# Attention across 16 heads per token: scores and P times V cut into smaller tiles of TensorE

**Profiler page.** How to read it: one execution, slowest core, us unless ns; L and a number is a source line. 1 busy time by engine, 2 the same in 40 slices (tenths; PEclk the granted TensorE clock), 3 DMA queues, 4 the chain that set the end, 5 groups by cost and what they waited for, 6 DMA issues and landing times. The chain is left out here.

```text
span 692.1 us, 19213 instructions
## 1 busy us (share of the span) xinstructions
PE 660.1 (95%) x7678; PEld 548.9 (79%) x7678; DVE 543.7 (79%) x1245; ACT 494.6 (71%) x1163; POOL 158.9 (23%) x285
## 2 busy tenths in 40 slices
PE   6999989999999999999999999999999999999795
PEld 6767758788888888888888888888788888888673
DVE  0624959979797889979797979798898979796963
ACT  3854748868686878787796968686778778695650
POOL 6002013040504032222223040504122222212300
PEclk9999999999999999999999999999999999999998
DMA  8987976564644637282726363554628273716021
GB/s 240 366 264 202 260 214 161 171 176 137 173 150 132 190 89 234 62 254 68 211 86 180 117 176 135 160 162 126 196 64 250 69 200 108 204 31 181 2 74 65
DMA packets 72089, 109.69 MB, mean 158 GB/s; under 512 B 13492, under 2 KB 39172, under 8 KB 69952
## 3 DMA queue, kind: packets, MB, share of 16 engines
q1 hardware_dynamic: 62944, 84.45, 40.3%
q0 software_dynamic: 9056, 24.01, 13.3%
HBM read 40.26 MB, written 20.97 MB: 88 GB/s over the span
## 5 line engine op out<-in xcount | busy, mean ns | idle before, releaser
L424 POOL DMA_DIRECT2D arena<-arena x105 | 64.0, 617 | 344.2 <-DVE arena L1315 307.4
L724 PE MATMUL Wp<-hi,w_hi 128*128 128x512 f32 x256 | 100.6, 393 | 5.3 <-issue 2.4
L1231 DVE SCALAR_TENSOR_TENSOR lo<-Wp,par,hi 128x128 fp32r<-128x128 f32 x240 | 65.8, 343 | 48.6 <-ACT hi L928 48.6
L967 ACT ACTIVATE arena<-Wp,bias,par 128x128 f32<-128x128 f32 x240 | 88.0, 456 | 20.4 <-PE Wp L535 19.9
L724 PE MATMUL Wp<-lo,w_hi 128*128 128x512 f32 x256 | 100.4, 392 | 0.0
L724 PE MATMUL Wp<-hi,w_lo 128*128 128x512 f32 x256 | 100.1, 391 | 0.0
L535 PE MATMUL Wp<-hi,w_hi 128*128 128x512 f32 x240 | 95.1, 396 | 0.0
L535 PE MATMUL Wp<-hi,w_lo 128*128 128x512 f32 x240 | 93.5, 390 | 0.0
L535 PE MATMUL Wp<-lo,w_hi 128*128 128x512 f32 x240 | 93.5, 389 | 0.0
L1078 ACT ACTIVATE arena<-Gp 128x512 f32<-128x512 f32 x64 | 38.2, 597 | 68.5 <-PE Gp L752 68.5
L1249 DVE SCALAR_TENSOR_TENSOR lo<-arena,par,hi 128x128 fp32r<-128x128 f32 x248 | 69.5, 347 | 18.2 <-ACT hi L998 18.0
(11 more groups left out here) (131 smaller groups left out, 1136.2 us busy)
## 6 DMA issues: line engine op xcount, KB each, us to landing
arena<-in_x_dram SPq DMA_DIRECT2D x16, 1024.0 KB, 7.1
out_dram<-arena SPq DMA_DIRECT2D x62, 256.0 KB, 3.5
arena<-arena SPq DMA_DIRECT2D x247, 64.0 KB, 2.5
arena<-in_L_cond_W_dec_dram SPq DMA_DIRECT2D x64, 240.0 KB, 5.6
arena<-arena POOLq DMA_DIRECT2D x217, 64.0 KB, 2.7
arena<-kp POOLq DMA_DIRECT2D x34, 256.0 KB, 5.4
arena<-kp SPq DMA_DIRECT2D x30, 256.0 KB, 4.0
u_scratch<-arena SPq DMA_DIRECT2D x4, 1024.0 KB, 7.2
```

What stands on the lines that cost most here:

```text
L424: pool.dma_start(group(kq, q, k), group(kn, k, q)).then_inc(k_moved_pool, 16)
L724: last = pe.matmul(w_bank(m), a[1][:, i, m * P:(m + 1) * P], b[:, i, :], start=(i == 0 and n == 0), stop=(i == KT - 1 and n == 2))
L967: last = act.activation(kn_v[:, m, q, :], w_bank(m)[:, q * N:(q + 1) * N], ACT.Identity, bias=bias[:, 0, m:m + 1], scale=factor(t + 1, DK, ...
L1231: last = dve.scalar_tensor_tensor(out=lo[:, i, c], in0=w_bank(i)[:, c], scalar=factor(n, SK, i, q), in1=hi[:, i, c].bitcast(f32), op0=ALU. ...
```

**Starting point.**

| What | Value |
|---|---|
| Time, median of 3 runs | 691.81 us |
| The profiled execution's own time, and its span | 693.9 us, 692.1 us |
| TensorE: products busy, weight loads busy | 660.1 us (95%), 548.9 us (79%) |
| TensorE: products, weight loads | 7678, 7678 instructions |
| VectorE busy | 543.7 us (79%) |
| ScalarE busy | 494.6 us (71%) |
| Copies into the diagonal on ScalarE (L1067), 64 | 67.6 us, 1057 ns each |
| Evictions of P times V (L1078), 64 | 38.2 us, 597 ns each |
| DMA queue q8 (instructions) | 61 packets, 1.00 MB, 0.6% of 16 engines' span |
| Mean granted TensorE clock | 0.995 |

**Reference program.**

```python
    def _L0_cond_ref(x, s, k_aff_w, k_aff_b, k_w, k_b, o_aff_w, o_aff_b, o_w, o_b):
        HEAD_NUM = 16
        EPS = 1e-08
        def modulated_linear(x, s, aff_w, aff_b, w, b):
            style = s @ aff_w.T + aff_b
            w_mod = w[None, :, :] * style[:, None, :]
            demod = jax.lax.rsqrt(jnp.sum(w_mod * w_mod, axis=2) + EPS)
            w_mod = w_mod * demod[:, :, None]
            return jnp.einsum('bni,boi->bno', x, w_mod) + b
        B, N, F = x.shape
        H = HEAD_NUM
        D = F // H
        kx = modulated_linear(x, s, k_aff_w, k_aff_b, k_w, k_b)
        kx = kx.reshape(B, N, H, D)
        q = k = v = kx
        scores = jnp.einsum('bnhd,bnjd->bnhj', q, k) / math.sqrt(D)
        A = jax.nn.softmax(scores, axis=-1)
        out = jnp.einsum('bnhj,bnjd->bnhd', A, v).reshape(B, N, F)
        out = modulated_linear(out, s, o_aff_w, o_aff_b, o_w, o_b)
        return out
    def _L1_cond_ref(x, mu, W_dec, b_dec, V):
        IN_DIM = 512
        OUT_DIM = 512
        MU_DIM = 256
        K = 30
        B = mu.shape[0]
        U = (mu @ W_dec + b_dec).reshape(B, IN_DIM + 1, K)
        param = jnp.einsum('bik,kj->bij', U, V)
        weight = param[:, :-1, :]
        bias = param[:, -1, :]
        out = jnp.einsum('bsd,bde->bse', x, weight)
        out = out + bias[:, None, :]
        return out
    x = x + _L0_cond_ref(x, cond_512, L0_cond_k_aff_w, L0_cond_k_aff_b, L0_cond_k_w, L0_cond_k_b, L0_cond_o_aff_w, L0_cond_o_aff_b, L0_cond_o_w, L0_cond_o_b)
    x = x + _L1_cond_ref(x, cond_512, L1_cond_W_dec, L1_cond_b_dec, L1_cond_V)
    return x
```

**Modification.** The scores of one group are no longer one product of 128 rows: each is split into two of 64 rows (two batch elements each) and 64 columns, which go to two banks. P times V reads the transposed P in `turned` directly, in products of 32 rows by 32 columns of weights with 32 columns; `p_diag`, its clearing and the copies into it are left out. Each of the four row tiles of a product goes to a bank of its own, so that the four banks are finished together, and ScalarE's evictions wait for the last product. The same holds for the row maxima in pairs of banks.

```diff
--- before.py
+++ after.py
...
@@ -97,14 +96,13 @@
         aq = kn
 
         bds = k_diag.rearrange("p (c m) -> p c m", c=Q)
-        bdp = p_diag.rearrange("p (c m) -> p c m", c=Q)
         bd_scores = k_diag.rearrange("p (q g c e) -> p q g c e", q=Q, g=GG, c=4)
-        bd_probs = p_diag.rearrange("p (c g q e) -> p c g q e", c=Q, g=GG, q=Q)
+        probs = turned.rearrange("p (G a g q e) -> p G a g q e", G=2, a=2, g=GG // 2, q=2)
         kn_v = kn.rearrange("p (q m n) -> p m q n", m=KT, q=Q)
 
         kq_v = kq.rearrange("p (h c n) -> p h c n", h=H, n=2)
         v_v = vt.rearrange("p (g q d) -> p g q d", g=GG, q=Q)
-        aq_v = aq.rearrange("p (h c n) -> p h c n", h=H, n=2)
+        aq_v = aq.rearrange("p (h g c n) -> p c h g n", h=H, g=GG, c=4)
         an_v = an.rearrange("p (q m n) -> p m q n", m=KT, q=Q)
         yb_v = yb.rearrange("p (q f) -> p q f", q=Q)
         xtok_v = xtok.rearrange("p (q f) -> p q f", q=Q)
@@ -163,7 +161,7 @@
               for a, slots in ((p_diag, NC), (vt, 2), (k_diag[:, 4096:6144], 2)) for n in range(slots)]
         u_raw = arena[:, at[0] - 4096:at[0] - 4096 + P * K]
         us = [a.rearrange("p (t q k) -> p t q k", t=T, q=Q)
-              for a in (turned, kq, turned, kq)]
+              for a in (turned, kq, p_diag[:, 0:2048], p_diag[:, 2048:4096])]
 
         u_dram = nc.dram_tensor("u_scratch", [T, P, KT, Q, KP], f32)
 
...
@@ -636,19 +634,24 @@
                         pe.wait_ge(k_placed_pool, 32 * t)
                     else:
                         pe.wait_ge(k0_placed, 64)
-                    for j in range(4):
-                        if later(t):
-                            y_there(pe, t - 2, j)
-                        elif prev:
-                            pe.wait_ge(act_aq, 4 * (t - 1) + j + 1)
-                        else:
-                            pe.wait_ge(dve_u, 16)
-                        for g in range(4 * j, 4 * j + 4):
+                    for G in range(2):
+                        for j in (2 * G, 2 * G + 1):
+                            if later(t):
+                                y_there(pe, t - 2, j)
+                            elif prev:
+                                pe.wait_ge(act_aq, 4 * (t - 1) + j + 1)
+                            else:
+                                pe.wait_ge(dve_u, 16)
+                        for g in range(8):
                             for c in range(4):
-                                last = pe.matmul(g_bank(j)[32 * c:32 * (c + 1), (g % 4) * P:(g % 4 + 1) * P],
-                                                 kp[:, g, c, :], bd_scores[:, :, g, c, :],
-                                                 start=True, stop=True)
-                        last.then_inc(pe_s, 1)
+                                for h in range(2):
+                                    p = slice(64 * h, 64 * (h + 1))
+                                    last = pe.matmul(g_bank(2 * G + h)[32 * c:32 * (c + 1), 64 * g:64 * (g + 1)],
+                                                     kp[p, 8 * G + g, c, :],
+                                                     bd_scores[p, 2 * h:2 * (h + 1), 8 * G + g, c, :],
+                                                     start=True, stop=True)
+                                    if (g, c) == (7, 3):
+                                        last.then_inc(pe_s, 1)
 
                     for j in range(4):
                         if nxt:
@@ -743,15 +746,18 @@
                 if cur:
 
                     pe.wait_ge(act_v, 4 * (t + 1))
-                    for j in range(4):
-                        if j % 2 == 0:
-                            pe.wait_ge(dve_bp, 2 * t + j // 2 + 1)
-                            pe.wait_ge(act_bp, 2 * t + j // 2 + 1)
-                        for g in range(4 * j, 4 * j + 4):
+                    for G in range(2):
+                        pe.wait_ge(dve_turned, 2 * t + G + 1)
+                        for g in range(8):
+                            n = 8 * G + g
                             for q in range(Q):
-                                last = pe.matmul(g_bank(j)[32 * q:32 * (q + 1), (g % 4) * P:(g % 4 + 1) * P],
-                                                 v_v[:, g, q, :], bd_probs[:, :, g, q, :], start=True, stop=True)
-                        last.then_inc(pe_pv, 1)
+                                for c in range(4):
+                                    p = slice(32 * c, 32 * (c + 1))
+                                    last = pe.matmul(g_bank(c)[32 * q:32 * (q + 1), E * n:E * (n + 1)],
+                                                     v_v[p, n, q, :], probs[p, G, q // 2, g, q % 2, :],
+                                                     start=True, stop=True)
+                                    if (n, q) == (GG - 1, Q - 1):
+                                        last.then_inc(pe_pv, 1)
                 if not prev:
                     transpose_u(1, range(4, 8))
                 if t + 2 < T:
@@ -1021,7 +1027,7 @@
                 def y_out(n):
 
                     if n == t - 1 and cur:
-                        act.wait_ge(dve_bp, 2 * (t + 1))
+                        act.wait_ge(pe_pv, 4 * (t + 1))
                     for b in range(y_by_act(n)):
                         act.wait_ge(pe_y, 4 * n + b + 1)
                         if n >= 1:
@@ -1056,27 +1062,14 @@
                         raw_u(n)
                 if cur:
 
-                    if not prev:
-                        act.wait_ge(cleared_p, NC + 1)
-                    for h in range(2):
-                        act.wait_ge(dve_turned, 2 * t + h + 1)
-                        c = slice(1024 * h, 1024 * (h + 1))
-
-                        for q in range(DQ, Q):
-                            p = slice(32 * q, 32 * (q + 1))
-                            last = act.activation(bdp[p, q, c], turned[p, c], ACT.Copy)
-                        last.then_inc(act_bp, 1)
-
-
                     if nxt:
                         act.wait_ge(k_moved, 16 * KS * (t + 1))
                         act.wait_ge(k_moved_pool, 16 * (16 - KS) * (t + 1))
                     else:
                         act.wait_ge(pe_an, 4)
                     for j in range(4):
-                        act.wait_ge(pe_pv, 4 * t + j + 1)
-                        act.activation(aq_v[:, :, 16 * j:16 * (j + 1), :],
-                                       g_bank(j).rearrange("p (c h n) -> p h c n", c=16, h=H), ACT.Copy)\
+                        act.wait_ge(pe_pv, 4 * (t + 1))
+                        act.activation(aq_v[:, j], g_bank(j).rearrange("p (g h n) -> p h g n", g=GG, h=H), ACT.Copy)\
                             .then_inc(act_aq, 1)
                 ahead = t + 2 < T
                 if ahead:
@@ -1236,7 +1229,7 @@
 
                 def row_maxima(j):
 
-                    dve.wait_ge(pe_s, 4 * t + j + 1)
+                    dve.wait_ge(pe_s, 4 * t + j // 2 * 2 + 2)
                     dve.tensor_reduce(rmax[:, 16 * j:16 * (j + 1)],
                                       g_bank(j).rearrange("p (a h n) -> p a n h", h=H, n=2), axis=AX.X, op=ALU.max)\
                         .then_inc(dve_max, 1)
...
@@ -1317,7 +1308,7 @@
                 def y_out(n):
 
                     if n == t - 1 and cur:
-                        dve.wait_ge(act_bp, 2 * (t + 1))
+                        dve.wait_ge(pe_pv, 4 * (t + 1))
                     for b in range(y_by_act(n), Q):
                         dve.wait_ge(pe_y, 4 * n + b + 1)
                         if n >= 1:
@@ -1346,7 +1337,7 @@
                     elif not prev:
                         dve.wait_ge(st_u[0], 16)
                     else:
-                        dve.wait_ge(st_u[2], 16)
+                        dve.wait_ge(pe_pv, 4 * t)
                     turn(0)
                     turn(1)
                 if prev and nxt:
@@ -1354,26 +1345,9 @@
                 if not prev:
 
                     demodulate(1)
-                    dve.wait_ge(dve_dem, 2)
-                    dve.memset(p_diag[:, NC * 4 * CC:8192], 0.0).then_inc(cleared_p, 1)
-                    for n in range(2 * CH - NC, 2 * CH):
-                        dve.wait_ge(pe_u, n + 1)
-                        dve.memset(p_diag[:, 4 * CC * place(n):4 * CC * (place(n) + 1)], 0.0).then_inc(cleared_p, 1)
                     copy_kp()
-                    dve.wait_ge(cleared_p, NC + 1)
-                if cur:
-
-                    for h in range(2):
-                        dve.wait_ge(dve_turned, 2 * t + h + 1)
-                        c = slice(1024 * h, 1024 * (h + 1))
-                        for q in range(DQ):
-                            p = slice(32 * q, 32 * (q + 1))
-                            last = dve.tensor_copy(bdp[p, q, c], turned[p, c])
-                        last.then_inc(dve_bp, 1)
                 if not prev:
-                    dve.wait_ge(act_bp, 2)
-                    dve.wait_ge(dve_bp, 2)
-                    dve.wait_ge(dve_kp, 2)
```

(14 more changed lines are left out.)

**Outcome.** The edit cost 37.7% of the run time.

The changed kernel takes 953.3 us (median of 4 runs, 948.88 to 958.53) against 692.28 us (4 runs, 690.77 to 693.69) for the kernel before: a ratio of 1.3774, 95% interval 1.3684 to 1.3864. The profiled execution has a span of 956.7 us and a mean granted TensorE clock of 0.863 (0.995 before).

What follows compares the result with a forecast made beforehand. TensorE was taken to bound the kernel: 11 us gained from P times V, less 16 x 0.2 for a later ScalarE, plus about 3 at the ends, made 11 us, so 681 us, range 662 to 704.

Steps and rivals of the forecast that it cites:

- TensorE sets the length of a step: Whole kernel: TensorE, busy 95% of the span, bounds it; only shortening its stream or its waits can shorten a step.
- its second possibility: Scores and P times V: doubled and quadrupled instructions outrun their fetch, giving about 703 us; slower was given 0.30.
- The rate of the pairs: Scores and P times V: weight load and product issue every 4 to 8.7 ns; P times V 2.1 to 4.4 us.
- the main term of the sum: P times V: 3.0 us a step instead of 3.7, a gain of 11 us over 16 steps.
- the way to the other side: Instruction fetch: a 256-instruction packet takes about 1.1 us, P times V about 4.6 us, scores save nothing; about 703 us.
- a later ScalarE eats the gain of the scores: Evictions after P times V: 1.8 us more ScalarE work mostly cancels the scores' gain of about 1.7 us a step.
- the copies into the diagonal free nothing on the path: ScalarE's 67.6 us of copies and VectorE's lie under the projections; dropping them saves only about 3 us, in end steps.

**Why the prediction was wrong.**

**The main cause.** The change makes 8192 more products on TensorE, each of them two instructions with its weight load, and TensorE's instructions come in blocks of 256, one at a time; where P times V takes them as fast as they come, its bursts of 128 pairs begin 3.45 us apart or more. P times V went from 128 pairs of weight load and product a step to 512. Its instructions ran dry after the one or two blocks already there and then after every 128 pairs: TensorE's waits for instructions ("issue" in the profile) before its products and before those of the scores come to 183 us (125.5 + 57.6), where the kernel before had about 1 us there. That the number is the cause was shown by cutting the old 128-row product into four of 32 columns, with the diagonal and everything else left: 878.25 us, as much as the new 32x32 products alone (873.47 us) within what single runs can tell, from 689.89 us. With half of the new products left out it was 729.89 us, and with all of them kept but long products (512 columns) put between them 818.3 us, against 696.78 us for the kernel before beside it. The Trainium skill, in "Runtime: NRT & Kernel Launch", section "Instruction fetch mechanics", says that an engine's instructions are refilled in blocks of 256 instructions and that crossing a boundary is mostly hidden. The bursts of exactly 128 pairs agree with the block of 256 instructions; that it is hidden holds here for the kernel before, almost everywhere, and not for this one.

**What bounds the kernel.** That TensorE sets the length of a step was right. But the forecast measured its stream in columns and in the pace of the pairs; the instructions that have to be fetched for it were only its second possibility.

**The rate of the pairs** was put at 4 to 8.7 ns, 3.0 us for the 512 pairs of P times V as the likeliest. A burst of 128 pairs that takes 1.27 us, about 0.2 us of it for the last one to end, starts them within 1.08 us, 8.5 ns apart. Without any wait P times V would have started its 512 pairs within 4.3 us. The old stage started its 128 within 3.43 us (3.70 less 0.27 for the last one to end), 27.0 ns apart; the forecast had divided the whole 3.70 us, with the end of the last one, and had 28.9 ns. So the main term of the sum, a gain of 0.7 us a step, was already a loss of about 0.9: the only short products in the old trace had given 8.7 ns, and the forecast bet on less.

**The fetch.** This step failed most, and it made the forecast wrong. The forecast named instructions that outrun their fetch as the way to the other side, but priced a block at the 1.1 us that its packet travels, which gave 4.6 us for P times V and 703 us. What counts is the time from one block to the next: 3.45 to 4.0 us in P times V when the transfers that put K on its diagonal were moved out of it, and up to 5.9 us with them. It is made of the travel, 1.0 us, and of about 1.1 us before and 1.4 us behind it in which nothing travels. The 512 pairs took 12.78 us in the step looked at. The old profile gave the travel outright, and the estimate took it for the whole. Of the rest it held one sign, one stop within the scores of the kernel before (waited for, us in total, times, longest):

```profile
PE Gp L648 <- issue: 0.9, 1, 0.9
```

**Transfers in the way.** The forecast left out that transfers of data hold up the fetch. In P times V of the step looked at the second wait was 4.1 us against 0.9 and 2.2 us for its neighbours, while K was moved to its diagonal. With these transfers put after P times V, no wait before its products was longer than 2.5 us, and the kernel with the new P times V alone went from 873.47 to 857.26 us, from 1.266 to 1.230 times the kernel before beside it.

**The clock** was not in the sum at all. In the step looked at the granted clock was 0.75 in P times V and 0.78 in the stage behind it, and unchanged work ran slower: the 240 transposes right behind P times V went from 32.6 to 48.9 us of busy time, the 256 that turn K into V from 31.9 to 48.3, the 512 products of z (the second layer's products with U) from 17.5 to 25.8. Together that is 41 us. It follows the waits: TensorE stood still from 383.9 to 388.0 us, and the granted clock, 1.00 until 384, was 0.50 from 388 to 396; with the products spread out the mean clock was 0.954 and not 0.887. What it costs by itself was not isolated.

**ScalarE.** The claim that a later ScalarE eats the gain of the scores could not show, as there was no gain: the new scores took 6.46 us instead of 3.64 in the step looked at, and alone they made the kernel 79 us slower. That the copies into the diagonal free nothing on the path was right: ScalarE's 67.6 us of copies went, ScalarE stood still for longer, and with P times V cut up the kernel that keeps the copies took 878.25 us where the one without them took 873.47. A dependency that the forecast missed makes TensorE wait for 12.2 us in all: the new scores begin with two banks, the second of which VectorE empties about 1 us later.

**The accounts.** In the profiled executions the span grew by 264.6 us (692.1 to 956.7). TensorE stood still for 194.6 us more: 182.2 us are the waits for instructions before the two stages (183.1 instead of 0.9), 12.2 us the second bank. It was busy for 70.0 us more: P times V went from 59.2 to 89.0 us, the scores from 59.6 to 52.1, and the three unchanged groups have 41 us. Together that makes 258 of the 264.6 us; 16 x 0.9 = 14 us of P times V's 29.8 are the pairs' own rate.

**What to carry to other kernels.**

Before a product is cut into smaller tiles, count instructions, not columns: here a sustained stream got 128 pairs every 3.5 us at best, 27 ns a pair, so products that already follow each other at 27.0 ns cannot gain by being cut once the blocks at hand are used up, however many tiles of the array they fill. Only the one or two blocks already there can go faster, so short bursts of up to about 128 pairs between long products are cheap, and the same products spread between long ones cost less (their waits fell from 121.4 to 57.7 us). It is the bunching that costs and not the total: a step of the changed kernel has 957 products and 956 weight loads, 7.5 blocks, which at 3.5 us each would need 26 us, an estimate, of the old step's 37. Where a profile shows idle time put down to "issue" and bursts of one constant count, look at the instruction queue.

**What the runs showed of the hardware.**

- A block of 256 instructions (16 KB) travels for about 1.1 us (mean of 125 packets in the kernel after), and bursts of 128 pairs begin 3.45 to 4.0 us apart in P times V with K's transfers moved away, up to 5.9 us apart with them. The kernel before took 3.6 us for its 128 pairs a stage, just above that bound.
- The next packet starts about 1.1 us after the first products of a block, and its own products start about 1.4 us after it has landed (488.80, 489.95, 490.87 and 492.26 us with K's transfers moved). Data transfers put off the start of a packet (2.84 us after its burst at 382.66 in the kernel after) and left its travel at 1.11 us.
- The first burst of P times V had 131 to 266 pairs in the kernel after, and up to 271 with the new P times V alone; TensorE never had more than about two blocks ahead. "Runtime: NRT & Kernel Launch" of the Trainium skill, section "Instruction fetch mechanics", gives TensorE a buffer of 2048 instructions, 1024 pairs. These traces show no such depth, and the measurement decides.
- Products of 32x32 on sixteen tiles were issued every 8.5 ns with their weight loads at a granted clock of 1.00, and products of 128x32 on four tiles at nearly the same rate (127 in 1.37 us, about 0.2 us of it for the last one to end: 9.2 ns). "TensorEngine Tiling (Array Packing)" of the Trainium skill, section "Instruction Overhead", gives about 60 cycles for each product; at 2.4 GHz that makes 25 ns, an estimate from that page; the bursts show a third of it over all tiles together. What a single tile would allow, no run tests.
